# A recommender tower on one core: the order of TensorE's work, layer 2 with its operands swapped, layer 3 on VectorE, and finer steps at both ends

### What is the reference?

```python
e = jnp.stack([tbl_0[ids[:, 0]], ..., tbl_25[ids[:, 25]]], axis=1)      # 2048 x 26 x 128
combined = jnp.concatenate([dense[:, None, :], e], axis=1)              # 2048 x 27 x 128
inter = jnp.einsum('bfd,bgd->bfg', combined, combined)[:, IU0, IU1]     # 351 pairs a < b
h = jnp.concatenate([dense, inter, dense], axis=1)                      # 2048 x 607
h = jnp.maximum(h @ W_top1 + b_top1, 0.0)                               # 512
h = jnp.maximum(h @ W_top2 + b_top2, 0.0)                               # 256
y = h @ W_top3                                                          # 2048 x 1
```

### Which lines change?

- PE's order: layer 1 of a duo runs ahead of the pair products of the next even tile; a pick stands between the last transposes and the products of an odd tile; no picks stand among the products any more; picks and transposes alternate behind them.
- Layer 2 takes `h1` (128 samples) as the weights and `w2` (256 columns) as the moving operand, one tile at a time. Its output has samples on partitions. DVE adds the bias and does relu, the product with `W_top3` and the sum (`finish`, two instructions a tile). The layer-3 matmuls and their evictions are gone.
- The first duo's picks are made per tile: 16 picks of 128 columns, with one 128x1024 compare each; three picks of the second duo move ahead of the products of tile 1.
- The low part of a table is computed from a copy in PSUM that ACT makes (`take_whole`), not from SBUF.
- The last duo's layers run per tile: tile 14's ahead of tile 15's products.
- All 8 tables are loaded on the SP queue; ids come per duo; the output is stored once at the end, 4 bytes to a sample, in two DMAs.

The diff, cut to its core:

```diff
+OPENING = ("p p t0 p p t1 p p t2 p p p t3 p t4 p D p n0 p p n1 p p n2 p p n3 n4 p").split()
+OPENED = OPENING.count("p") - 2 * PICKS
...
@@ PE program @@
+            def spread(m):
+                u, i, k = item(m)
+                at, width = (i * P, P) if i is not None else (0, COLS)
...
+                for op in range(ops_of(m)):
+                    pe.wait_ge(onehot_done, first_op(m) + op + 1)
+                    if op == ops_of(m) - 1 and m + 2 < ITEMS:
+                        spread(m + 2)
+                    here = onehot[:, (first_op(m) + op) % 4, :].rearrange("k (c s) -> k c s", c=each)
+                    for c in range(each):
                         for part in range(2):
+                            mm = pe.matmul(pick_ps[m % 2][:, 0:width], parts[:, k, part, op * each + c, :], here[:, c, :],
...
-            def layer2(u):
-                for n in range(H2 // P):
-                    for c in range(H1 // P):
-                        if n == 0:
-                            pe.wait_ge(h1_ready, 4 * u + max(c + 1, 3))
-                        mm = pe.matmul(l2_ps(n), w2[:, c, n * P:(n + 1) * P], h1[:, c, :], start=(c == 0), stop=(c == H1 // P - 1))
-                    mm.then_inc(l2_done, 1)
-            def layer3(u):
-                pe.wait_ge(h2_ready, 2 * u + 2)
-                for c in range(H2 // P):
-                    mm = pe.matmul(l3_ps, small[:, 6 + c:7 + c], h2[:, c, :], start=(c == 0), stop=(c == H2 // P - 1))
-                mm.then_inc(l3_done, 1)
+            def layer2(v, i):
+                for c in range(H1 // P):
+                    pe.wait_ge(h1_ready, 4 * v + c + 1)
+                    mm = pe.matmul(l2_ps(v, i), h1[:, c, i * P:(i + 1) * P], w2[:, c, :], start=(c == 0), stop=(c == H1 // P - 1))
+                mm.then_inc(l2_done, 1)
...
             for u in range(DUOS):
-                more = u + 1 < DUOS
-                if u >= 1:
-                    layer1(u - 1)
-                if more:
-                    for k in range(EARLY[u]):
-                        pick(PICKS * (u + 1) + k)
-                if u >= 1:
-                    layer2(u - 1)
-                for b in range(BATCHES - 1):
-                    turn(2 * u + 1, b)
-                if u >= 1:
-                    layer3(u - 1)
-                turn(2 * u + 1, BATCHES - 1)
-                left = list(range(PICKS * (u + 1) + EARLY[u], PICKS * (u + 2))) if more else []
+                left = list(items_of(u + 1)) if u + 1 < DUOS else []
+                if u == 0:
+                    left = left[OPENED:]
+                elif u < DUOS - 1:
+                    turn(2 * u + 1, 0)
+                    turn(2 * u + 1, 1)
+                    pe.wait_ge(dots_out, GROUPS * (2 * u + 1))
+                    layer2(u - 1, 0)
+                    turn(2 * u + 1, 2)
+                    layer2(u - 1, 1)
+                    turn(2 * u + 1, 3)
+                    turn(2 * u + 1, 4)
+                    pick(left.pop(0))
+                else:
+                    pe.wait_ge(dots_out, GROUPS * (2 * u + 1))
+                    layer2(u - 1, 0)
+                    layer2(u - 1, 1)
+                    turn(2 * u + 1, 0)
+                    turn(2 * u + 1, 1)
+                    pe.wait_ge(y_ready, 2 * u)
+                    layer1(u)
+                    turn(2 * u + 1, 2)
+                    layer2(u, 0)
+                    turn(2 * u + 1, 3)
+                    turn(2 * u + 1, 4)
                 for k in range(GROUPS):
                     dot_group(2 * u + 1, k)
-                    if k % 2 == 1 and len(left) > 3:
-                        pick(left.pop(0))
-                if more:
-                    turn(2 * u + 2, 0)
-                    turn(2 * u + 2, 1)
+                if u + 1 < DUOS:
+                    for b in range(BATCHES):
+                        while len(left) > (BATCHES + 1 - b if b < BATCHES - 1 else 1):
+                            pick(left.pop(0))
+                        turn(2 * u + 2, b)
                     pick(left.pop(0))
-                    turn(2 * u + 2, 2)
-                    turn(2 * u + 2, 3)
-                    pick(left.pop(0))
-                    turn(2 * u + 2, 4)
-                    pick(left.pop(0))
+                    layer1(u)
                     for k in range(GROUPS):
                         dot_group(2 * u + 2, k)
-            layer1(DUOS - 1)
-            layer2(DUOS - 1)
-            layer3(DUOS - 1)
+            layer1(DUOS)
+            layer2(DUOS, 1)
@@ DVE program @@
             def take_low(k):
                 dve.wait_ge(hi_ready, k + 1)
-                nc.vector.tensor_tensor(parts[:, k, 1, :, :], stage[k], parts[:, k, 0, :, :].bitcast(F32), ALU.subtract
+                dve.wait_ge(whole_ready, k + 1)
+                nc.vector.tensor_tensor(parts[:, k, 1, :, :].rearrange("p c d -> p (c d)"),
+                                        dot_both[:, :, :, :].rearrange("p b t s -> p (b t s)"),
+                                        parts[:, k, 0, :, :].bitcast(F32).rearrange("p c d -> p (c d)"), ALU.subtract
                                         ).then_inc(lo_ready, 1)
+            def finish(v, i):
+                n = v * 2 + i if v < DUOS - 1 else TILES - 2 + i
+                dve.wait_ge(l2_done, n + 1)
+                nc.vector.tensor_tensor(l2_ps(v, i), l2_ps(v, i), b2_w3[:, 0, :], ALU.add).then_inc(biased, 1)
+                dve.wait_ge(biased, n + 1)
+                nc.vector.scalar_tensor_tensor(weighed[:, :], l2_ps(v, i), 0.0, b2_w3[:, 1, :], ALU.max, ALU.mult,
+                                               accum_out=y[:, n:n + 1]).then_inc(y_ready, 1)
@@ ACT program @@
+            def take_whole(k):
+                if k >= 1:
+                    act.wait_ge(lo_ready, k)
+                act.wait_ge(table_here[k], 16)
+                nc.scalar.copy(dot_both[:, :, :, :].rearrange("p b t s -> p (b t s)"), stage[k].rearrange("p c d -> p (c d)")
+                               ).then_inc(whole_ready, 1)
@@ SP program @@
-            for k in range(0, PICKS, 2):
+            for k in range(PICKS):
                 sp.dma_start(stage[k], picked_in[k]).then_inc(table_here[k], 16)
...
+            with nc.allow_non_contiguous_dma(reason="2048 results, one word each"):
+                sp.wait_ge(y_ready, TILES - 1)
+                sp.dma_start(out[:, 0:TILES - 1], y[:, 0:TILES - 1]).then_inc(y_stored, 16)
+                sp.wait_ge(y_ready, TILES)
+                sp.dma_start(out[:, TILES - 1:], y[:, TILES - 1:]).then_inc(y_stored, 16)
```

More of the change, by code:

```diff
@@ L116, in build @@
         stage = [s.rearrange("p (c d) -> p c d", c=CHUNKS) for s in stage]
-        ids_raw = rows[0:PICKS, 1, 0:BATCH // DIM, :].rearrange("k f d -> k (f d)").bitcast(I32)
         feat_ps = [ps(f"feat_ps{k}", [P, TB, P]) for k in range(2)]
-        dot_ps = [ps(f"dot_ps{k}", [P, QG, P]) for k in range(BANKS)]
+        dot_both = ps("dot_both", [P, BANKS, QG, P])
+        dot_ps = [dot_both[:, k, :, :] for k in range(BANKS)]
         ids_ps = [ps(f"ids_ps{k}", [P, 2 * COLS]) for k in range(2)]
@@ L125, in build @@
         idx_here = sem("idx_here")
-        ids_here = [sem(f"ids_here{k}") for k in range(2)]
+        ids_here = [sem(f"ids_here{i}") for i in range(2)]
         small_here = sem("small_here")
@@ L157, in build, with l1_ps, l2_ps, load_pairs @@
         l2_done = sem("l2_done")
-        h2_ready = sem("h2_ready")
-        l3_done = sem("l3_done")
+        biased = sem("biased")
         y_ready = sem("y_ready")
[L161 to L175, removed]
+        y_stored = sem("y_stored")
+        def l1_ps(v, n):
+            _, at, width = unit(v)
+            if v >= DUOS - 1 and n >= BANKS:
+                return pick_ps[n - BANKS][:, 0:width]
+            return dot_ps[n % BANKS].rearrange("p t s -> p (t s)")[:, 0:width]
+        def l2_ps(v, i):
+            if v >= DUOS - 1:
+                return ids_ps[v - DUOS + 1][:, 0:H2]
+            return dot_ps[i].rearrange("p t s -> p (t s)")[:, 0:H2]
+        def load_pairs(eng, v, c, xs):
+            u, to, width = unit(v)
+            lanes = scratch[u % 2] if width == COLS else scratch[u % 2, to // P:to // P + 1]
             for x in xs:
@@ L273, in turn @@
                 mm.then_inc(feat_done, 1)
[L275 to L286, removed]
+            def spread(m):
+                u, i, k = item(m)
+                at, width = (i * P, P) if i is not None else (0, COLS)
+                pe.wait_ge(ids_ready, u + 1)
+                pe.matmul(ids_ps[m % 2][:, 0:width], sel[:, k:k + 1].broadcast_to([PICKS, P]), ids_f[:, u % 2, at:at + width],
+                          start=True, stop=True).then_inc(spread_done, 1)
@@ L287, in pick @@
+            def pick(m):
+                u, i, k = item(m)
+                width = P if i is not None else COLS
+                each = CHUNKS // ops_of(m)
+                if m < PICKS:
                     pe.wait_ge(hi_ready, k + 1)
```

(162 more changed lines are left out.)

205 lines of the change are left out of this document (82 added, 123 removed).

### What does the profiler show before the change?

How to read it: one execution, slowest core, us unless ns; L and a number is a source line. 1 busy time by engine, 2 the same in 40 slices (tenths; PEclk the granted TensorE clock), 3 DMA queues, 4 the chain that set the end, 5 groups by cost and what they waited for, 6 DMA issues and landing times.

```text
span 435.0 us, 7353 instructions
## 1 busy us (share of the span) xinstructions
PE 389.3 (89%) x2832; PEld 345.3 (79%) x2832; DVE 187.8 (43%) x180; ACT 164.2 (38%) x361; POOL 282.4 (65%) x297
## 2 busy tenths in 40 slices
PE   1878977799999989999999989999899989999947
PEld 1767976698898879888798879988798969988735
DVE  7797743503474126802376035822367034700100
ACT  3434334143444234343344334442443434353402
POOL 7887777777777777777777777776777747500000
PEclk9999989699999999999999999999999999999969
DMA  8911323332233321432234322433234312411030
GB/s 307 370 36 51 92 53 101 78 88 56 66 100 78 92 68 50 114 91 66 65 95 86 87 64 59 111 75 84 56 87 90 91 30 68 100 16 33 3 64 0
DMA packets 41938, 36.14 MB, mean 83 GB/s; under 512 B 30872, under 2 KB 34088, under 8 KB 41904
## 3 DMA queue, kind: packets, MB, share of 16 engines
q0 software_dynamic: 9216, 18.89, 16.5%
q1 hardware_dynamic: 30553, 14.45, 12.6%
q10 hardware_dynamic: 2135, 2.33, 1.5%
HBM read 30.09 MB, written 5.55 MB: 82 GB/s over the span
## 4 chain that ended last, share of the span: by engine, by line
PE 75%; POOL 13%; issue 6%; ACT 2%; DMA 2%; DVE 1%; SPq 1%; ACTq 0%; DVEq 0%; POOLq 0%
PE pick_ps L297 24%; PE dot_ps L318 21%; POOL rows L256 13%; PE dot_ps L329 9%; PE feat_ps L272 6%; PE dot_ps L357 6%; PE dot_ps L324 3%; PE ids_ps L280 2%; PE dot_ps L363 2%; DVE feats L432 1%; ACT feats L521 1%; PE pick_ps L329 1%; DMA rows<-in_tbl,idx 1%; SPq L215 1%; DMA pairs<-scratch 0%
## 5 line engine op out<-in xcount | busy, mean ns | idle before, releaser
L256 POOL DMA_INDIRECT rows<-in_tbl,idx x288 | 279.6, 971 | 94.1 <-issue 85.2
L443 DVE TENSOR_TENSOR onehot<-ids_ps,row_of 128x1024 fp32r<-128x1024 f32 x128 | 151.1, 1222 | 152.1 <-PE ids_ps L280 149.8
L297 PE MATMUL pick_ps<-onehot,parts 128*128 128x256 f32 x1024 | 157.1, 298 | 9.4 <-ACT parts L511 7.1
L297 PEld LDWEIGHTS pick_ps<-onehot,parts 128*128 128x128 f32 x1024 | 133.1, 194 | 18.6 <-issue 9.7
L318 PE MATMUL dot_ps<-feats 128*107 128x104 f32 x1024 | 107.3, 263 | 14.3 <-ACT feats L521 8.2
L318 PEld LDWEIGHTS dot_ps<-feats 128*107 128x107 f32 x1024 | 103.0, 175 | 18.2 <-issue 16.4
L521 ACT COPY feats<-pick_ps 128x128 f32<-128x128 f32 x128 | 43.1, 454 | 126.8 <-PE pick_ps L297 126.8
L531 ACT COPY dots<-dot_ps 107x416 f32<-107x416 f32 x128 | 64.7, 506 | 52.6 <-PE dot_ps L318 51.5
L432 DVE COPY feats<-feat_ps 128x512 f32<-128x512 f32 (+1 forms) x40 | 26.5, 662 | 63.3 <-PE feat_ps L272 63.3
L272 PE MATMUL feat_ps<-ident,rows 128*128 128x128 f32 x304 | 42.9, 278 | 10.0 <-DVE feats L432 5.1
L329 PE MATMUL dot_ps<-pairs,w1p 120*128 120x256 f32 (+1 forms) x180 | 45.4, 387 | 5.9 <-DMA pairs<-scratch 5.9
(11 more groups left out here) (26 smaller groups left out, 48.2 us busy)
## 6 DMA issues: line engine op xcount, KB each, us to landing
scratch<-dots SPq DMA_DIRECT2D x64, 84.5 KB
rows<-in_tbl,idx POOLq DMA_INDIRECT x288, 2.5
dots<-in_picked SPq DMA_DIRECT2D x3, 512.0 KB, 7.0
dots<-in_picked ACTq DMA_DIRECT2D x3, 512.0 KB, 8.0
rows<-in_dense SPq DMA_DIRECT2D x16, 64.0 KB
dense_t<-in_dense_t SPq DMA_DIRECT2D x8, 128.0 KB, 2.4
w1p<-in_w1p SPq DMA_DIRECT2D x1, 768.0 KB, 13.6
feats<-in_picked SPq DMA_DIRECT2D x1, 512.0 KB, 11.8
```

The lines of the kernel that those rows point to most:

```text
L256: pool.indirect_dma_start(out=rows[:, t % 2, slot, :], out_offset=None, in_=tables[f][:, :], in_offset=bass.IndirectOffsetOnAxis(ap=idx[:, ...
L297: mm = pe.matmul(pick_ps[g % 2][:, 0:COLS], parts[:, k, part, half * HALF + c, :], onehot[:, (2 * g + half) % 4, c, :], start=(half == 0 a ...
L443: nc.vector.tensor_tensor(onehot[:, (2 * g + half) % 4, :, :], ids_ps[g % 2][:, 0:COLS].unsqueeze(1).broadcast_to([P, HALF, COLS]), row_of ...
```

### How fast was the old version?

| quantity | value |
|---|---|
| median of 3 runs (lowest, highest) | 436.62 us (435.82 to 436.76) |
| profiled execution: its time, its span | 436.83 us, 435.0 us |
| PE busy | 389.3 us (89%) |
| DVE busy | 187.8 us (43%) |
| ACT busy | 164.2 us (38%) |
| POOL busy; its 288 gathers; idle ahead of them | 282.4 us (65%); 279.6 us; 94.1 us |
| PE idle at `dot_ps` L318 on ACT `feats` L521 | 8.2 us in 8 waits |
| PE idle at `feat_ps` L272 on DVE `feats` L432 | 5.1 us in 9 waits |
| PE idle at `feat_ps` L272 on the gathers' DMA | 4.9 us in 3 waits |
| mean granted clock of PE | 0.98 of full speed |
| PE records of layer 3 (L363), 150 to 350 us | 16, 4.1 us in all |

### What happened to the run time?

New time over old: 1.0375, so slower.

| kernel | median (lowest to highest) | ratio to before, 95% interval |
|---|---|---|
| before | 436.22 us (435.61 to 436.76) | |
| after | 451.97 us (450.54 to 454.27) | 1.0375 [1.034, 1.0411] |

A forecast was written before the change was run, and what follows sets the result against it. PE was taken to set the pace in the middle, with POOL just under it. Gains in middle, opening and end gave 436.6 - 15.5 - 3 - 1 = 417 us, rounded up to 418 for contention, 8 in 10 between 411 and 427.

The forecast's parts named there:

- The opening: First duo's picks and tables: rows some 7 us sooner, twice the matmuls at near 0.13 us each, net gain 3 us.
- The idle room: In the opening: PE has enough idle time for the doubled matmuls of the per-tile picks; no size given.
- The gathers: In the opening: the copy in PSUM ends gathers stretched to 2.45 us instead of 0.95; rows come some 7 us sooner.
- The middle: Six duos paced by PE: 2.6 us gained in each, 15.5 us in all, from layer 3's matmuls and most holes.
- the holes: In the middle: 2.56 us of PE idle time in 50 us, filled by layer 1 or a pick, 0.9 us a duo left.
- The end: Last duo's split layers and the tail: 1 us gained net, after a tail shorter by about 6 us.
- the wait for tile 14's pairs: At the end: half the last duo's layers, now before tile 15's products, may wait for its pairs; no size given.
- The predicted shorter tail: At the end: halving layer 1 and layer 2's 3.73 us and dropping layer 3 shortens the tail by about 6 us.
- The forecast's rival: Opening 20 us later through costly 128-column picks, PE, DVE and chained ACT copies, then POOL sets pace: 440 us; slower 0.03.

### Why was the prediction wrong?

**The main cause.** The change made the first duo's picks per tile, in matmuls of 128 columns, and with them TensorE stayed at the lower of its two clock levels (1.2 instead of 2.4 GHz) for the first 55 us. With the first duo's picks made per duo again, 256 columns to a matmul, and the opening's order that this brings, the kernel takes 423.2 us instead of 452.0, which turns the loss into a gain of 2.8%. Two things make up the 28.8 us. 18.5 us are the clock: with the same 16 picks and the same number of matmuls, but each streaming its columns twice, the kernel takes 433.5 us. The other 10.3 us go with the doubled set of picks. The rest of the outcome is two losses at the end, 14.5 us for the last duo's split layers and 6.0 us for the store of single words, and a gain in the middle.

**The opening, the step that failed first.** The prediction priced a 128-column matmul at 0.13 us, from 8 of 256 columns in 1.21 us, and gave the opening a net gain of 3 us. At the upper level the price was right: 16 in 2.00 us are 0.125 us each. At the lower level it is 3.67 / 16 = 0.229 us, and the change lengthened the stay there. The idle room that the prediction named for them was also too small. With every column streamed twice, and so at the upper level, tile 0's products start at 38.05 us against 38.78 in the kernel before, and up to there the room was enough. But five of the 16 picks come behind tile 0's products, 10.9 us in which PE has no idle time. Tile 2's products and the first duo's layer 1 were done 18.5 us later than before. The trace of before showed the lower level too, unread: 16 matmuls of 256 columns took 3.26 us from 12.19 us on, and 8 took 1.21 us from 15.58 us on. There the clock rose while PE ran little but those picks. In the kernel after it rose only during tile 0's pair products: 64 records took 7.65 us, where 6.50 is usual, and the picks behind them took 2.00 us each. The Trainium skill, page "TensorE: Matmul & The Clock Gate", section "What's actually happening", says that "the default state is throttled, and activity releases the throttle". A run with four 512-column matmuls ahead of the first pick agrees on the two levels (granted clock 1.00 beside picks of 2.00 us, 0.50 beside 3.67 us). But PE was busy without a gap from 9 to 55 us of the kernel after, and that activity did not release it.

**The gathers, right.** The prediction had them some 7 us sooner, once the low parts were computed from PSUM. They took 0.94 us each, none 2.45 us, and the last one ended at 370.5 us instead of 377.1. These 6.6 us were of no use, because PE reached each tile's rows later still.

**The middle, right and undersized.** 15.5 us were predicted, from layer 3's 0.95 us a duo and all but 0.9 us of the holes. Measured: a duo takes 45.7 us instead of 49.5, 22.6 us over six duos. PE is busy in 50.00 of 50 us, where it was 47.44, so the 0.9 us that were kept back were not needed, and the whole 2.56 us went. With layer 3's 0.95 us that is 3.5 of the 3.8 us a duo; the rest stays open.

**The end, the other step that failed.** The prediction had 1 us gained there, and named the wait for tile 14's pairs ahead of tile 15's products without a price. The end lost 19.0 us. With the last duo's layers put back together, 14.5 us come back. Tile 14's 29 loads of pairs go out on one queue in 11.7 us, as soon as its products are stored, while PE has only layer 2 and two batches of transposes (some 5 us) to do; it then sat idle 0.74, 2.42 and 4.66 us, and the granted clock, 1.00 from 380 to 400 us, was 0.74 on the mean from 400 to 420 us. Tile 14's layer 2, 8 records, took 3.53 us there, nearly as long as the 16 records of the duo before it just ahead (3.72 us). Before, the same wait existed once, ahead of the last layer 1; the split made it two. Storing rows instead of words gives 6.0 us back: the last store of single words ended 8.5 us after its issue, where the last store of the kernel before, one row, took 1.6 us (433.45 to 435.0) and the transposed output, stored as 16 rows, 1.7 us. That store's form was in the diff and got no term in the sum at all. The predicted shorter tail did come, with 4.2 of its 6 us: from the end of tile 15's products to the last store's issue it is 17.4 us instead of 21.6 (411.89 to 433.45), a gain which the two losses buried.

**The forecast's rival.** It gave 440 us for a 128-column pick that costs more than half of a 256-column one and an opening 20 us later. The opening was indeed 18.5 us later, and a 128-column matmul did cost far more than half at either level: 16 took 2.00 us against 2.18 at the upper, 3.67 against 3.78 at the lower. The forecast's own price, 0.13 us against 0.15, already said so. What it lacked was the level, and the delay came through the clock and the second set of picks. The chain of copies was not the cause, as it stayed as it was when the streamed columns were doubled and 18.5 us came back, and POOL did not hold the pace afterwards: from 110 to 380 us PE waited for nothing. That 20 us came so near 18.5 is partly luck. A slower kernel got a chance of only 0.03, with the price of a pick read from a row at the upper level.

**The sum, in the end.** -22.6 in the middle, +18.5 at the opening and +19.0 at the end are +14.9 us, which is the span's 449.9 - 435.0. That the losses measured one by one (28.8, 14.5 and 6.0 us) are larger than these two is because they stand against the kernel after with one part repaired, which gains on the kernel before at those places too: 7.7 us until tile 2's products are done (92.5 against 100.2 us), and with all three parts undone 3.0 us from tile 14's to the end (34.8 against 37.8). With all three losing parts undone the kernel takes 403.1 us, 7.6% less than before.

### What carries over to other kernels?

A finer step at the start of this kernel halved the columns of each matmul, and TensorE then stayed at its lower clock. Whether another kernel does the same has to be looked up in its trace: look at the length of one instruction form in the opening against the same form in the middle, not only at its busy share. Splitting the last unit of work pays only if what stands between the two halves covers the round trip of the first half's data. Here that was store, 29 issues and loads, 16.6 us from the end of tile 14's products to the last pair matmuls. And price every DMA that the end of the kernel waits for; here one store of single words cost 6.0 us, more than layers 2 and 3 of a duo (4.7 us).

### What did the runs show of the hardware?

- TensorE can be at its lower level for 45 us on end with no gap in its work: 16 matmuls of 128 columns took 3.67 us from 9 to 55 us of the kernel after. It was so in all four profiles with per-tile picks of 128 columns, except for the first two picks where four matmuls of 512 columns had run just before.
- The clock also fell among picks of 256 columns. In the run with the first duo's picks per duo, PE was idle for 0.36, 0.40 and 1.44 us between 20 and 28.5 us; then two groups of 8 of its matmuls took 1.77 and 1.97 us instead of 1.2, and the granted clock of 28 to 33 us was 0.66.
- More columns took less time: 16 matmuls of 128 columns 3.67 us, the same 16 with 256 columns 2.18 us once the clock had risen, because they ran at different levels. At one level the difference is small, 2.00 to 2.18 us at the upper and 3.67 to 3.78 us at the start, at the lower. That the weight loads set the pace of the narrow ones would fit, but was not shown.
- The granted clock in the profile can read 1.00 while PE runs at the lower level: it did from 9 to 55 us of the kernel after, and read 0.50 for picks of the very same 3.67 us in the run with four leading matmuls. The Trainium skill, page "TensorE: Matmul & The Clock Gate", section "Seeing it yourself", warns that the trace's clock events have been "observed to be unreliable"; this trace agrees.
- In the kernel before, each gather that ran beside a VectorE subtraction of 128x1024 with both operands in SBUF was stretched, to 1.71 to 2.54 us. An addition of 128x512, also with both in SBUF, ran at 40.29 us beside a gather of 0.94 us and did not stretch it. With one operand in PSUM every gather of the opening but the first took 0.94 to 0.95 us.
- A last store of 128 or 256 single words ended 7.5 to 8.6 us after its issue, in five profiles; one of 16 rows of 512 bytes 1.7 to 1.8 us after, in two. The Trainium skill, page "DMA: Bandwidth & Descriptors", section "Specifications", says that below 512 bytes the DMA does a read-modify-write; that fits, but no run here shows the mechanism.
